# The low halves' placements go out from ScalarE's queue instead of GpSimd's: an eight-core attention and channel-mix layer

## The chip, the cores and the metric

The kernel runs on all 8 cores of one Trainium2 chip, four on each of its two dies. Every core runs the same program on its own slice of the data, and no core waits for another. A core has TensorE (matrix products and transposes), VectorE, ScalarE, GpSimd and SyncE, each of which takes its instructions strictly in order; they meet through semaphores. Each engine used here to start DMA transfers (SyncE, ScalarE, GpSimd) has a queue of its own for them. The metric is the device time of the slowest core in microseconds.

## The reference

One layer on 4096 tokens of 256 channels: causal attention with 16 heads of 16 channels, then a gated channel mix that looks one token back.

```python
def layer(x):                                   # x: (1, 4096, 256)
    x = x + attn(layernorm(x))
    return x + ffn(layernorm(x))

def attn(x):                                    # 16 heads, d_k = 16
    q, k, v = x @ wq.T, x @ wk.T, x @ wv.T      # split into heads
    scores = q @ k.T / sqrt(d_k)                # per head, causal mask
    return (softmax(scores) @ v) @ wo.T

def ffn(x):
    x_prev = shift_by_one_token(x)
    xr = mu_r * x + (1 - mu_r) * x_prev
    xk = mu_k * x + (1 - mu_k) * x_prev
    r = sigmoid(xr @ W_r.T)
    return r * (square(relu(xk @ W_k.T)) @ W_v.T)
```

## The kernel before

Each core answers for an eighth of the queries, in eight runs of 62 tokens (with one halo token each) and a "mini" run of 16, and works out keys and values for all 4096 tokens. The keys come in eight chunks of 512 tokens (chunk 0 to 7; the queries are a ninth part, "q").

**One chunk.** SyncE loads 512 KB of tokens into `values` (`x_load`). VectorE takes their statistics (`stats`, L796 to L856), GpSimd works out the reciprocal root and scales the tokens (`rstd` L611, `scale` L624). TensorE transposes them (`xturn`, L1043; L1038 for the queries), ScalarE copies the two halves of the result out of PSUM (L694). TensorE multiplies by the weight (`project`, L1059: two steps of four matmuls, one for each half of the output channels). For scores nearly as exact as in float32, a projection is kept as two float16 numbers: ScalarE rounds the bank to the high half (L711 into `hi`), VectorE subtracts that from the bank and so gets the low half (L864 into `lo`, which raises `lo_ready`). Then DMAs move both to their place in `keys` (or `queries`): for each of two groups of heads, 16 partitions take the low half and twice 16 the high half. This is a **placement**, written by `put_band` (L476). In the step `bands` SyncE places the high halves (four DMAs), and GpSimd the low ones (two DMAs), each after a wait for the halves. Chunks 6 and 7 are placed in steps of their own, `band`, paced by the maxima.

**The rest.** TensorE computes scores once for the row maxima (`max`, L1097, with VectorE's reduction L882 to `row_max`), GpSimd splits the negated maxima in parts (`negmax`, L652 to L659), and TensorE turns them (`turn_max`). Scores are then computed again in the other orientation (L1003), ScalarE takes the exponential (L739), TensorE multiplies with the values (`pv`, L1167), and the tail steps normalise, project and mix.

**What sets the order.** A string written out by hand, `ORDER`, deals steps from eight streams into one plan. Each engine walks the same plan from start to end and issues its own share of each step, so two steps' order is the same on all engines, and a wait in one step holds all of that engine's later steps. `own_bank` gives TensorE's steps one of seven PSUM banks in turn in the early part, and waits until the engine that reads the step that had the bank before is done with it. Around the change the plan reads, by streams: `project` 0, `wturn` wv, `ones` 0, **`bands` 0**, `xturn` 1, `stats` 3, `rstd` 3, `scale` 3, `project` 1, `wturn` wq, values and `xturn` q, **`bands` 1**, `xturn` 2, `stats` 4, `project` q, a value, **`bands` q**, `x_load` 5, `project` 2 with values, **`bands` 2**, `xturn` 3, two values, first maxima, `rows_load` 3, `x_load` 6 and 7, `project` 3, **`bands` 3**, a value, `xturn` 4, and so on to **`bands` 5** ahead of `xturn` 6. `x_load` 5 and later stand behind placements of high halves in SyncE's queue.

Of the kernel before, what the change touches and what calls it, by code (L numbers as in the profile page):

```python
# [54 lines left out]
PARTS = 3  # L55
# [167 lines left out]
def attention_mix(nc, a):  # L223
    plan = make_plan()
    number, count, unit_of, units, score_unit, score_steps = {}, {}, {}, [], {}, []
    for step in plan:
        kind = step[0]
# [48 lines left out]
    with ExitStack() as ctx:  # L276
# [117 lines left out]
        lo_ready = sem("lo_ready")  # L394
        hi_mini_ready = sem("hi_mini_ready")
        lo_mini_ready = sem("lo_mini_ready")
# [58 lines left out]
        def halves(which):  # L455

            if which == "q":
                return q_hi[:, :, 0:QM], q_lo[:, :, 0:QM]
            return hi[:, which % HSLOTS], lo[:, which % HSLOTS]
# [110 lines left out]
        @block.gpsimd  # L570
        def _(pool):
            nc.gpsimd.memset(half_minus[:], -0.5).then_inc(ones_ready, 1)
            nc.gpsimd.memset(pow_by[:, 0:2], -0.5).then_inc(ones_ready, 1)
            nc.gpsimd.memset(pow_by[:, 2:4], 0.5).then_inc(ones_ready, 1)
            nc.gpsimd.memset(pow_by[:, 4:5], -0.5).then_inc(ones_ready, 1)
            nc.gpsimd.memset(pow_by[:, 5:6], 0.5).then_inc(ones_ready, 1)
            nc.gpsimd.memset(ones[:], 1.0).then_inc(ones_ready, 1)
            pool.wait_ge(ones_ready, 6)
            for e in range(2):
                pool.dma_start(tri[64 * e:64 * e + RUN], a["tri"]).then_inc(consts_loaded, 16)  # L580
                pool.dma_start(eye_big[64 * e:64 * e + RUN], a["eye_big"]).then_inc(consts_loaded, 16)
            pool.dma_start(eye_h[:], a["eye_h"]).then_inc(consts_loaded, 16)

            for step in plan:
                kind = step[0]
                if step == ("wstat", "wk"):
                    pool.wait_ge(pow_in_ready, 1)
                    nc.gpsimd.tensor_tensor(pow_out[:, 0:4], pow_in[:, 0:4], pow_by[:, 0:4], ALU.pow)\
                        .then_inc(pow_ready, 1)
                elif kind == "beta":  # L590
                    pool.wait_ge(pow_in_ready, 2)
                    nc.gpsimd.tensor_tensor(pow_out[:, 4:6], pow_in[:, 4:6], pow_by[:, 4:6], ALU.pow)\
                        .then_inc(pow_ready, 1)
                elif kind == "ones":

                    j = step[1]
                    pool.wait_ge(work_ready, unit_of["xturn", min(j + 1, NT - 1), NC - 1] + 1)
                    chunk = values[:, TB * VB * j:TB * VB * (j + 1)].rearrange("p (n v) -> p n v", v=VW)
                    last = nc.gpsimd.memset(chunk[:, :, DK:VW], 1.0)
                    if j == NT - 1:  # L600
                        last = nc.gpsimd.memset(values[:, KB * VB:], 1.0)
                    last.then_inc(ones_ready, 1)
                elif kind == "rstd":
                    which = step[1]
                    pool.wait_ge(stats_ready, number["stats", which] + 1)
                    if which == "q":
                        spans = [(P, KB, KB + QT), (RS, KB + QT, KB + QT + 1)]
                    else:
                        spans = [(P, TB * which, TB * (which + 1))]
                    for p, i0, i1 in spans:  # L610
                        last = nc.gpsimd.tensor_tensor(rstd[0:p, i0:i1], var_eps[0:p, i0:i1], half_minus[0:p, 0:i1 - i0],  # L611
                                                       ALU.pow)
                    last.then_inc(rstd_ready, 1)
                elif kind == "scale":
                    which = step[1]
                    pool.wait_ge(rstd_ready, number["rstd", which] + 1)
                    if which == "q":
                        pool.wait_ge(xqp_loaded, 16)
                        tiles = [(P if i < QT else RS, KB + i, xqp[:, i]) for i in range(QT + 1)]
                    else:  # L620
                        pool.wait_ge(x_loaded[which], 16)
                        tiles = [(P, TB * which + k, x_in[:, which, k]) for k in range(TB)]
                    for p, i, src in tiles:
                        last = nc.gpsimd.tensor_scalar(src[0:p], src[0:p], rstd[0:p, i:i + 1], 1.0, ALU.mult, ALU.mult)  # L624
                    last.then_inc(scaled, 1)
                elif kind == "bands":
                    which = step[1]
                    pool.wait_ge(lo_ready, number["project", which, 1] + 1)
                    if which == "q":
                        pool.wait_ge(lo_mini_ready, 1)  # L630
                    put_band(pool, which, 1 if which == "q" else PARTS - 1, True)
                elif kind == "band" and step[2] == PARTS - 1:
                    _, which, band, e = step
                    pool.wait_ge(lo_ready, number["project", which, 1] + 1)
                    pool.wait_ge(max_done, maxima_before[step])
                    put_band(pool, which, band, True, (e,))
                elif kind == "stats2":
                    t = step[1]
                    p = tokens_of(t)
                    pool.wait_ge(var2_ready, number[step] + 1)  # L640
                    nc.gpsimd.tensor_tensor(ve2[0:p, 1, t:t + 1], ve2[0:p, 0, t:t + 1], half_minus[0:p, 0:1], ALU.pow)\
                        .then_inc(rstd2_ready, 1)
                elif kind == "negmax":
                    _, R, g = step
                    slot = unit(R, g) % MAX_SLOTS
                    pool.wait_ge(neg_ready, unit(R, g) + 1)
                    if R:
                        pool.wait_ge(max_turned_ready, unit(R - 1, g) + 1)
                    columns = [main_parts(slot)] + ([mini_parts(slot)] if R == 0 else [])
                    parts, scaled_parts = ([(neg_max[:, slot, n, :, 0:2] if i == 0 else neg_max[:, slot, n, :, 2],  # L650
                                             [to[:, :, m] for m in range(2)]) for i, to in enumerate(columns)] for n in range(2))
                    nc.gpsimd.tensor_scalar(neg_max[:, slot, 1, :, 0:len(runs_of(R))], neg_max[:, slot, 0, :, 0:len(runs_of(R))], 1 / BIG, 1.0, ALU.mult, ALU.mult)\  # L652
                        .then_inc(max_high_ready, 1)
                    for negated, (high, _) in parts:
                        last = nc.gpsimd.tensor_scalar(high, negated, 1 / BIG, 1.0, ALU.mult, ALU.mult)
                    last.then_inc(max_high_ready, 1)
                    pool.wait_ge(max_high_ready, 2 * (unit(R, g) + 1))
                    for scaled_max, (high, low) in scaled_parts:
                        last = nc.gpsimd.tensor_tensor(low, scaled_max, high, ALU.subtract)  # L659
                    last.then_inc(max_parts_ready, 1)  # L660
                elif step in masked_through:
                    _, R, g, b, h = step
                    s = number[step]
                    pool.wait_ge(probs_ready, s + 1)
                    for kb, at, first in BLOCKS[R][b]:
                        for n in range(2):
                            if kb == own_block(2 * R + n + 1):
                                at += RC * n - first
                                own = probs[0:RUN, s % PSLOTS, :, at:at + RC]
                                nc.gpsimd.affine_select(own, own, [[0, 2], [1, RC]], ALU.is_ge, 0.0, base=-1, channel_multiplier=-1)\  # L670
                                    .then_inc(probs_masked, 1)
                elif kind == "late_load":
                    pool.wait_ge(v_ready, FREED_CHUNKS * TB)
                    nc.gpsimd.memset(mix_old[:, :, :, 0:1], 0.0).then_inc(old_zero, 1)

        @block.scalar
        def _(act):
            act.dma_start(eye[:], a["eye"]).then_inc(eye_loaded, 16)
            for step in plan:
# [26 lines left out]
                elif kind == "project":  # L706
                    _, which, oc = step
                    act.wait_ge(work_ready, u + 1)
                    if oc == 0:
                        free_halves(act, which)  # L710
                    nc.scalar.copy(halves(which)[0][:, oc], bank).then_inc(hi_ready, 1)  # L711
                elif kind == "project_mini":
                    act.wait_ge(work_ready, u + 1)
                    nc.scalar.copy(q_hi[:, :, QM:QS], bank[:, 0:2 * RS].rearrange("p (o t) -> p o t", o=2)).then_inc(hi_mini_ready, 1)
# [619 lines left out]
```

## Time and profile before

| | us |
|---|---|
| three timed runs | 330.65, 331.83, 341.85 |
| their median | 331.83 |
| the profiled execution | 329.26 |
| its span on the slowest core (core 0) | 327.5 |
| spans of all 8 cores | 325.2 to 327.5 |
| TensorE busy, of the span | 305.8 (93%) |
| VectorE busy | 246.3 (75%) |
| ScalarE busy | 217.7 (66%) |
| GpSimd busy | 73.2 (22%) |

The profile is of one execution on its slowest core; times inside it count from the span's start. The profiled execution's own time lies 1.8 us above its span, and the median of the runs 2.6 us above the profiled execution. Engines overlap, so the busy times don't add up to the span: what sets the end is read from the chain of waits, followed back from the last instruction.

### The profile page before, as it was taken

What the parts mean: (1) busy time and instruction counts of PE and PEld (TensorE: products, weight loads), DVE (VectorE), ACT (ScalarE), POOL (GpSimd) and SP (SyncE); (2) the same over time, 40 slices, a digit from 0 to 9 for tenths busy, and PEclk for the clock granted to TensorE, in tenths of its full rate; (3) what the DMA queues carried; (4) which work ended last, traced back from release to release, by engine and by line L of the source; (5) the groups of instructions that cost most, each with busy time, mean ns of one, the idle gap of its engine ahead of it and who ended that gap; (6) DMA issues with size and microseconds to landing.
All of it is one profiled execution on the core that took longest, in us unless ns stands there. A gap on an engine that the chain in (4) does not pass through costs nothing.

```text
span 327.5 us, 15200 instructions; the slowest of 8 cores (325.2 to 327.5 us)
## 1 busy us (share of the span) xinstructions
PE 305.8 (93%) x6796; PEld 216.0 (66%) x6796; DVE 246.3 (75%) x538; ACT 217.7 (66%) x317; POOL 73.2 (22%) x213
## 2 busy tenths in 40 slices
PE   8889999499998999999999999999999999999895
PEld 8536666265676676666675677677776677676673
DVE  3797254898977689698988979997998998971022
ACT  1345343043777777574985878878888888889932
POOL 5289434363123121102100202110100102020010
PEclk9999999799999999999999999999999999999999
DMA  6986799866018000001101000000000000000000
GB/s 187 270 198 123 119 175 167 99 101 96 20 49 185 27 5 25 4 2 35 53 4 36 21 26 19 3 4 5 14 11 3 19 6 4 4 2 21 4 2 19
DMA packets 10066, 17.76 MB, mean 54 GB/s; under 512 B 2202, under 2 KB 5226, under 8 KB 9978
## 3 DMA queue, kind: packets, MB, share of 16 engines
q1 hardware_dynamic: 8832, 14.23, 20.0%
q0 software_dynamic: 1024, 2.47, 5.1%
q8 instruction: 54, 0.88, 1.1%
q14 instruction: 12, 0.10, 0.1%
q10 hardware_dynamic: 144, 0.07, 0.1%
HBM read 9.02 MB, written 0.53 MB: 29 GB/s over the span
## 4 chain that ended last, share of the span: by engine, by line
PE 51%; DVE 27%; DMA 8%; issue 6%; ACT 4%; SPq 2%; POOL 1%; POOLq 0%; ACTq 0%; DVEq 0%
DVE row_max L882 20%; PE ctx_ps L1167 14%; PE banks L1097 10%; PE banks L1003 7%; PE banks L1059 5%; PE banks L1079 5%; DMA values<-core_x 5%; DMA early<-core_wv 4%; ACT probs L739 3%; PE banks L1215 3%; DVE bn L796 2%; PE banks L1234 2%; PE banks L1043 1%; PE banks L1110 1%; DVE shared L938 1%
## 5 line engine op out<-in xcount | busy, mean ns | idle before, releaser
L882 DVE TENSOR_REDUCE row_max<-banks 128x1 f32<-128x512 f32 x288 | 179.1, 683 | 23.7 <-PE banks L1097 17.2
L739 ACT ACTIVATE probs<-banks,pow_out 128x1008 f32<-128x1008 f32 (+3 forms) x164 | 161.7, 1036 | 25.9 <-PE banks L1003 24.0
L1097 PE MATMUL banks<-keys,queries 59*64 59x512 f16 (+3 forms) x704 | 91.5, 360 | 7.2 <-DVE row_max L882 5.6
L1167 PE MATMUL ctx_ps<-probs,values 128*32 128x126 f32 (+1 forms) x2656 | 82.1, 264 | 1.3 <-issue 1.3
L1003 PE MATMUL banks<-queries,keys 59*64 59x126 f16 (+1 forms) x2656 | 76.2, 215 | 1.4 <-ACT probs L739 1.4
L1167 PEld LDWEIGHTS ctx_ps<-probs,values 128*32 128x32 f32 x2656 | 62.9, 109 | 14.3 <-issue 10.6
L1003 PEld LDWEIGHTS banks<-queries,keys 59*64 59x64 f16 x2656 | 57.9, 106 | 9.7 <-ACT probs L739 3.5
L1097 PEld LDWEIGHTS banks<-keys,queries 59*64 59x64 f16 x704 | 30.2, 105 | 37.2 <-DVE row_max L882 23.4
L670 POOL TENSOR_SCALAR_AFFINE_SELECT probs<-probs 62x126 f32<-62x126 f32 x64 | 18.8, 294 | 129.0 <-ACT probs L739 128.8
L1079 PE MATMUL banks<-wvT,shared 128*128 128x256 f32 x128 | 33.9, 392 | 0.2 <-DVE row_max L882 0.2
L1059 PE MATMUL banks<-shared,wkT 128*128 128x512 f32 x64 | 31.6, 628 | 1.8 <-ACT shared L694 1.5
L711 ACT CAST halves<-banks 128x512 f16<-128x512 f32 x16 | 9.4, 586 | 31.4 <-PE banks L1059 31.4
L1079 PEld LDWEIGHTS banks<-wvT,shared 128*128 128x128 f32 x128 | 22.5, 190 | 7.6 <-issue 3.8
L705 ACT COPY values<-banks 128x256 f32<-128x256 f32 x32 | 11.9, 375 | 16.4 <-PE banks L1079 12.8
L1059 PEld LDWEIGHTS banks<-shared,wkT 128*128 128x128 f32 x64 | 11.9, 198 | 14.0 <-issue 10.7
L796 DVE BATCH_NORM_STATS2 bn<-values 128x6 f32<-128x256 f32 x32 | 11.2, 410 | 8.6 <-DMA values<-core_x 8.6
L864 DVE TENSOR_TENSOR halves<-banks,halves 128x512 f16<-128x512 f32 x16 | 10.7, 685 | 7.6 <-ACT halves L711 7.6
L652 POOL TENSOR_SCALAR neg_max<-neg_max 128x4 f32<-128x4 f32 (+1 forms) x16 | 3.3, 204 | 56.5 <-DVE neg_max L889 56.5
L611 POOL TENSOR_TENSOR rstd<-var_eps,half_minus 128x4 f32<-128x4 f32 (+1 forms) x10 | 9.8, 980 | 20.2 <-DVE var_eps L856 18.7
L897 DVE RECIPROCAL recip<-banks 126x16 f32<-126x16 f32 (+3 forms) x7 | 1.6, 226 | 16.3 <-PE banks L1183 16.3
L624 POOL TENSOR_SCALAR values<-values,rstd 128x256 f32<-128x256 f32 x28 | 13.0, 483 | 0.7
L476 POOL DMA_DIRECT2D keys<-halves x16 | 8.8, 548 | 17.1 <-DVE row_max L882 9.7
(122 smaller groups left out, 246.7 us busy)
## 6 DMA issues: line engine op xcount, KB each, us to landing
values<-core_x SPq DMA_DIRECT2D x8, 512.0 KB, 14.2
keys<-halves SPq DMA_DIRECT2D x32, 128.0 KB, 4.8
keys<-halves POOLq DMA_DIRECT2D x16, 128.0 KB, 5.2
keys<-core_key_rows SPq DMA_DIRECT2D x16, 88.0 KB
shared<-core_xqp SPq DMA_DIRECT2D x1, 640.0 KB, 9.3
queries<-ctx_sb SPq DMA_DIRECT2D x4, 144.0 KB, 4.9
queries<-max_turned SPq DMA_DIRECT2D x32, 1.0 KB
shared<-core_xq SPq DMA_DIRECT2D x4, 126.0 KB
```

The lines of the kernel that those rows point to most:

```text
L624: last = nc.gpsimd.tensor_scalar(src[0:p], src[0:p], rstd[0:p, i:i + 1], 1.0, ALU.mult, ALU.mult)
L670: nc.gpsimd.affine_select(own, own, [[0, 2], [1, RC]], ALU.is_ge, 0.0, base=-1, channel_multiplier=-1)\
L705: nc.scalar.copy(dst, bank[:, 0:D].rearrange("p (h d) -> p h d", d=DK)).then_inc(v_ready, 1)
L739: nc.scalar.activation(probs[:, s % PSLOTS, :, 0:w], scores[:, 2 * (s % 2):2 * (s % 2) + 2, 0:w], ACT.Exp, scale=pow_out[:, 5:6]).then_inc ...
L796: last = nc.vector.bn_stats(bn[0:p, i], src)
L864: nc.vector.tensor_tensor(low[:, oc], bank, high[:, oc], ALU.subtract).then_inc(lo_ready, 1)
L882: nc.vector.reduce_max(row_max[:, slot, e, n, c:c + 1], bank, AXX).then_inc(max_done, 1)
L1003: last = nc.tensor.matmul(out[head_rows(half, 64), e, at:at + TQ - first], keys_of(g, h, e, P * kb + 64 * half, 64), by_run(queries_of(g, ...
L1059: last = nc.tensor.matmul(bank, wT[name][:, c, P * oc:P * (oc + 1)], xqT[:, c, 0:QM] if which == "q" else xT[:, which, c], start=(c == 0), ...
L1079: last = nc.tensor.matmul(bank[:, 0:D], xT[:, j, c, P * k:P * (k + 1)], wT["wv"][:, c], start=(c == 0), stop=(c == NC - 1))
L1097: last = nc.tensor.matmul(bank[head_rows(x, 64), at:at + w], queries_of(g, x, e, slice(RS * r, RS * (r + 1))), keys_of(g, x, e, T * c, w), ...
L1167: last = nc.tensor.matmul(ctx_ps[32 * i:32 * i + 32, first:TQ], values[:, v0:v0 + 32], probs[:, slots[x], e, at:at + TQ - first], start=(k ...
```

## The change

The six lines of the step `bands` leave GpSimd's walk through the plan and stand, with the same waits and the same two DMAs, in ScalarE's. SyncE's high halves, chunks 6 and 7 and all arithmetic stay as they are. The step keeps its place in the plan, so on each engine its place among the steps is given. Lines between the two places move up by six in the changed file (ScalarE's copy L694 is L688 there, L711 is L705, L705 is L699).

```diff
@@ -623,12 +623,6 @@
                     for p, i, src in tiles:
                         last = nc.gpsimd.tensor_scalar(src[0:p], src[0:p], rstd[0:p, i:i + 1], 1.0, ALU.mult, ALU.mult)
                     last.then_inc(scaled, 1)
-                elif kind == "bands":
-                    which = step[1]
-                    pool.wait_ge(lo_ready, number["project", which, 1] + 1)
-                    if which == "q":
-                        pool.wait_ge(lo_mini_ready, 1)
-                    put_band(pool, which, 1 if which == "q" else PARTS - 1, True)
                 elif kind == "band" and step[2] == PARTS - 1:
                     _, which, band, e = step
                     pool.wait_ge(lo_ready, number["project", which, 1] + 1)
@@ -709,6 +703,12 @@
                     if oc == 0:
                         free_halves(act, which)
                     nc.scalar.copy(halves(which)[0][:, oc], bank).then_inc(hi_ready, 1)
+                elif kind == "bands":
+                    which = step[1]
+                    act.wait_ge(lo_ready, number["project", which, 1] + 1)
+                    if which == "q":
+                        act.wait_ge(lo_mini_ready, 1)
+                    put_band(act, which, 1 if which == "q" else PARTS - 1, True)
                 elif kind == "project_mini":
```

The first place is ScalarE around the first of the moved steps. Before, from chunk 0's transposes to the copy of the turned query weight (`wkT`, `wvT`, `wqT` are the turned weights, `shared` the transposed tokens):

```order
L694 COPY shared<-banks 128x512 [waits work_ready] x2
L711 CAST halves<-banks 128x512 [waits work_ready] x2
L686 COPY wvT<-banks 128x512 [waits work_ready]
L694 COPY shared<-banks 128x512 [waits work_ready] x2
L711 CAST halves<-banks 128x512 [waits work_ready] x2
L686 COPY wqT<-banks 128x512 [waits work_ready]
```

The same stretch of ScalarE in the changed kernel:

```order
L688 COPY shared<-banks 128x512 [waits work_ready] x2
L705 CAST halves<-banks 128x512 [waits work_ready] x2
L680 COPY wvT<-banks 128x512 [waits work_ready]
L476 DMA keys<-halves 16x4x1024 [waits lo_ready]
L476 DMA keys<-halves 16x4x1024
L688 COPY shared<-banks 128x512 [waits work_ready] x2
L705 CAST halves<-banks 128x512 [waits work_ready] x2
```

Two DMAs, the first with a wait for VectorE's `lo_ready`, now stand between the copy of `wvT` and the copies of chunk 1's transposes.

The second place is GpSimd from the scaling of chunk 2 on. Before:

```order
L624 TENSOR_SCALAR values<-values,rstd 128x256 [waits x_loaded2,rstd_ready]
L624 TENSOR_SCALAR values<-values,rstd 128x256 x3
L599 MEMSET values 128x64 [waits work_ready]
L476 DMA keys<-halves 16x4x1024 [waits lo_ready]
L476 DMA keys<-halves 16x4x1024
L611 TENSOR_TENSOR rstd<-var_eps,half_minus 128x4 [waits stats_ready]
```

And in the changed kernel:

```order
L624 TENSOR_SCALAR values<-values,rstd 128x256 [waits x_loaded2,rstd_ready]
L624 TENSOR_SCALAR values<-values,rstd 128x256 x3
L599 MEMSET values 128x64 [waits work_ready]
L611 TENSOR_TENSOR rstd<-var_eps,half_minus 128x4 [waits stats_ready]
L624 TENSOR_SCALAR values<-values,rstd 128x256 [waits x_loaded3,rstd_ready]
```

The two DMAs and their wait are gone between the memset for chunk 0 (`ones`) and `rstd` of chunk 3. On GpSimd the step stood behind the scaling of the queries and of chunk 2; ScalarE has no share in those.

The third place is ScalarE around the last moved step, chunk 5's. Before:

```order
L711 CAST halves<-banks 128x512 [waits high_placed3,low_placed3,work_ready]
L711 CAST halves<-banks 128x512 [waits work_ready]
L694 COPY shared<-banks 128x512 [waits work_ready]
L724 COPY max_turned<-banks 4x384 [waits m_loaded0,work_ready]
L694 COPY shared<-banks 128x512 [waits work_ready]
```

In the changed kernel:

```order
L705 CAST halves<-banks 128x512 [waits high_placed3,low_placed3,work_ready]
L705 CAST halves<-banks 128x512 [waits work_ready]
L476 DMA keys<-halves 16x4x1024 [waits lo_ready]
L476 DMA keys<-halves 16x4x1024
L688 COPY shared<-banks 128x512 [waits work_ready]
L724 COPY max_turned<-banks 4x384 [waits m_loaded0,work_ready]
L688 COPY shared<-banks 128x512 [waits work_ready]
```

Here the DMAs come between chunk 5's casts and the copies of chunk 6's transposes and of a turned maximum.

## Rows read from the trace of the kernel before

**Rows 1.** The page: DMA share in 40 slices (tenths); the chain's shares by engine.
```profile
DMA  6986799866018000001101000000000000000000
...
PE 51%; DVE 27%; DMA 8%; issue 6%; ACT 4%; SPq 2%; POOL 1%; POOLq 0%; ACTq 0%; DVEq 0%
```

**Rows 2.** The chain of waits, 0 to 90 us: start us, us, engine, tile, line.
```profile
23.52 0.60 DVE halves L864
...
24.26 0.63 PE banks L1023 x4
...
29.86 3.44 PE banks L1059 x8
...
39.39 0.59 ACT halves L711
...
43.72 14.91 DMA values<-core_x
...
77.78 3.67 PE banks L1059 x8
```

**Rows 3.** ScalarE's timeline, 18 to 37 us: start, us, operation, idle before and releaser.
```profile
18.27 0.59 ACT L686 COPY wvT<-banks 128x512 f32<-128x512 f32 x1 [0.40 <-PE banks L1023]
19.00 1.07 ACT L694 COPY shared<-banks 128x512 f32<-128x512 f32 x2
...
27.48 0.37 ACT L705 COPY values<-banks 128x256 f32<-128x256 f32 x1 [1.97 <-POOL values L599]
...
36.81 0.59 ACT L711 CAST halves<-banks 128x512 f16<-128x512 f32 x1 [1.34 <-PE banks L1059]
```

**Rows 4.** VectorE's timeline: chunk 0's low halves, chunk 6's statistics.
```profile
23.45 1.27 DVE L864 TENSOR_TENSOR halves<-banks,halves 128x512 f16<-128x512 f32 x2
...
58.66 1.41 DVE L796 BATCH_NORM_STATS2 bn<-values 128x6 f32<-128x256 f32 x4 [5.77 <-DMA values<-core_x]
```

**Rows 5.** TensorE's timeline, around 20 us and around 60 us.
```profile
18.30 1.09 PE L1043 MATMUL banks<-eye,values 128*128 128x128 f32 x8
20.12 3.70 PE L1059 MATMUL banks<-shared,wkT 128*128 128x512 f32 x8 [0.72 <-ACT shared L694]
...
61.33 0.35 PE L1097 MATMUL banks<-keys,queries 59*64 59x128 f16 x6 [3.86 <-DVE row_max L882]
...
62.52 3.33 PE L1059 MATMUL banks<-shared,wkT 128*128 128x512 f32 x4
```

**Rows 6.** Issues of DMAs: queues' timelines; GpSimd's placements (ns min/median/max); their group (busy, mean, idle before).
```profile
0.79 0.48 SPq L514 DMA_DIRECT2D early<-core_wk  x1
0.79 0.43 ACTq L678 DMA_DIRECT2D eye<-core_eye  x1
24.47 2.48 SPq L476 DMA_DIRECT2D keys<-halves  x4
L476 POOL DMA_DIRECT2D keys<-halves x16: 512/530/603, 27.3 to 203.0; - x16
...
L476 POOL DMA_DIRECT2D keys<-halves x16 | 8.8, 548 | 17.1 <-DVE row_max L882 9.7 <-DVE halves L864 6.9 <-issue 0.5
```

**Rows 7.** TensorE by windows: stretch, its length, busy (count), granted clock, DMA share, GB/s.
```profile
62.00:63.00 1.00, 0.94 (x9) 0.50 0.83 100
...
65.00:66.00 1.00, 1.00 (x4) 0.86 0.06 12
```

**Rows 8.** Timelines of ScalarE and VectorE around chunk 5's halves.
```profile
74.62 0.59 ACT L711 CAST halves<-banks 128x512 f16<-128x512 f32 x1 [1.13 <-PE banks L1059]
...
75.63 0.47 ACT L724 COPY max_turned<-banks 4x384 f16<-4x384 f16 x1
76.58 0.59 ACT L694 COPY shared<-banks 128x512 f32<-128x512 f32 x1 [0.48 <-PE banks L1043]
...
75.24 0.69 DVE L864 TENSOR_TENSOR halves<-banks,halves 128x512 f16<-128x512 f32 x1 [0.46 <-ACT halves L711]
```

**Rows 9.** The eight loads of 512 KB into `values`, issue to landing.
```profile
DMA to landing us min/median/max: 5.7/14.2/20.3
```

## The prediction

> **What bounds the kernel now.** I read the chain of waits first, then the timelines of the engines on it where the moved step stands, then the clock. The chain's shares [rows 1] give TensorE 51%, VectorE 27%, GpSimd 1% and ScalarE 4%: the engine that loses work was not on the path, and the one that gets it is on it only by what it hands to TensorE. So the question is less how long the DMAs take to issue than what stands behind them in ScalarE's queue. The chain between 0 and 90 us [rows 2] goes through VectorE until its subtraction of chunk 0's low half (23.52), then TensorE from 24.26 on, without a gap, to ScalarE's cast of chunk 2 at 39.39, SyncE's issues, the load issued at 43.72 that lands 14.91 us later, to chunk 6's statistics at 58.66 [rows 4], and on through VectorE and TensorE. What the reader is to see: only about half a microsecond lies between TensorE's project of chunk 1, which starts at 20.12 and takes 3.70 [rows 5], and the 24.26 at which the chain goes on on TensorE.
>
> **What is removed.** Fourteen issues on GpSimd (two for each of chunks 0 to 5 and for the queries) of 530 ns [rows 6], 7.4 us in all. GpSimd is 1% of the chain [rows 1], and the one wait for it near the first of them is ScalarE's 1.97 us before it copies a value at 27.48 [rows 3]; that was for the memset ahead of the placement, and TensorE ran on meanwhile, having other banks. Worth nothing. Nobody but the maxima waits for the placed halves, so an earlier landing gains nothing either.
>
> **What is added: chunk 0.** On ScalarE the step follows the copy of `wvT`, which ends at 18.27 + 0.59 = 18.86 [rows 3]. VectorE's low halves of chunk 0 stand behind the statistics of the queries and of chunk 2 and end at 23.45 + 1.27 = 24.72 [rows 4]. Nothing in VectorE's work up to there needs what ScalarE does after 18.86, so that time stays. ScalarE is held until 24.72 and then issues two DMAs. Bounds for one: 0.43 (ScalarE's only issue now) and 2.48 / 4 = 0.62 (SyncE's, of the same form) [rows 6]; I take 0.62, the same form. So ScalarE goes on at 24.72 + 0.05 + 1.24 = 26.0 instead of 19.00 [rows 3]: **7.0 us** late.
>
> Behind it stand the copies of chunk 1's transposes, and `project` 1 on TensorE needs both. TensorE takes its steps in order, so the turn of wq, values and the queries' transposes queue up too. `project` 1 starts at 27.1 instead of 20.12. TensorE ended its transposes at 18.30 + 1.09 = 19.4 [rows 5], so it stands idle for 7.7 us. Here the granted clock comes in. After an idle of 3.86 us [rows 5] it stood at 0.50, that is 1.2 GHz, and was back at 2.4 GHz between 65 and 66 us, where the window's mean is 0.86 [rows 7], about 4 us after work began at 61.33. Four matmuls of `project` took 3.33 us there, against 3.70 for eight at 20.12 [rows 5]. Four microseconds at half clock cost **2.0 us**. Bounds: 0, if the clock were not lowered, and 3.7, if all eight matmuls of `project` 1 ran at half clock.
>
> Off this goes the slack: `project` 1 ended at 20.12 + 3.70 = 23.82 [rows 5] and TensorE went on at 24.26 [rows 2], because the bank of the next step was freed by the low half of chunk 0. That is 0.44. So TensorE's work from 24.26 on is 7.0 + 2.0 - 0.44 = **8.6 us** late.
>
> Does it stay? TensorE ran from 24.26 to the cast at 39.39 without a gap [rows 2], so nothing is made up there. Chunk 2's cast releases SyncE's high halves, and behind those in the same queue stand the loads of chunks 6 and 7; so the load issued at 43.72 goes out 8.6 us later. It took 14.91 us [rows 2] because the DMA engines are nearly full, 0.7 to 0.9, in the slices from 33 to 65 us [rows 1], with the queries' halves, three loads and the halves of chunks 2 and 3, all of which are issued behind the same delayed projections. I let the whole pile shift and keep 14.91. After 58.66 no term of the chain hangs on a fixed time, so the 8.6 goes to the end.
>
> **What is added: chunks 1 to 4 and the queries.** Here ScalarE comes to the step when the low halves are done or nearly so, and pays 1.24 us, for chunks 3 and 4 a short wait besides. Each is hidden at first sight. Chunk 1's lies before the copies of chunk 2's transposes, which TensorE needs only after `project` q, 3.44 us long [rows 2]. The queries' lies in the 1.34 us for which ScalarE waits before the next cast [rows 3]. Chunk 2's and 3's delay transposes whose projections come after several values and maxima, and chunk 3's ends well before the wait for chunk 6 at 58.66. Chunk 4's has two values, a turn and six maxima between it and `project` 5. Price 0; each costs 1.24 if its cover is gone, which the upper end takes in for one of them.
>
> **What is added: chunk 5.** The low half ends at 75.24 + 0.69 = 75.93 [rows 8]. Two issues bring ScalarE to 77.2. Then come the copy of a transpose (0.59), of a turned maximum (0.47) and of the second transpose (0.59) [rows 8], together to 78.85; now that last copy starts at 76.58 and ends at 77.17. `project` 6 needs it and starts at 77.78, on the chain [rows 2]. So 78.85 + 0.05 - 77.78 = **1.1 us**, with the bounds 0 (if the maxima ahead of it hold TensorE as long) and 1.7.
>
> **The sum.** 8.6 + 1.1 = 9.7 us on the profiled execution's 329.26: 339.0. The median of the runs is 331.83, 2.6 above the profiled execution, and the lowest run 330.65 is 1.4 above it; I add 2.0, the middle: **341.0**, 9.7 above 331.3, or 2.9%.
>
> **The rivals.** *The load's landing takes up the delay.* If chunk 6's load is bound by the traffic around it and not by when it is issued, it lands at 58.66 all the same, and VectorE's wait before it covers the delay. The deciding point is how fast a load can land: 14.91 - 8.6 = 6.3 us after its issue. The fastest of eight took 5.7 [rows 9], so it can be. Against it: that one was the first of all, on empty queues, and here the traffic ahead of the load shifts with it. VectorE's wait for the landing begins after the maxima of the first unit, which are delayed too, so not all is covered: at most the 5.77 us that VectorE now waits [rows 4], which leaves 8.6 - 5.8 + 1.1 = 3.9, so 335.2, not slower by what can be told apart.
>
> *Two queues share what issues them.* ScalarE's issue at 0.79 took 0.43 beside SyncE's of 0.48 at the same instant [rows 6]: neither looks drawn out. Against that row stands a rule of the Trainium skill (Perfetto Trace Analysis, DMA Instruction — HWDGE): the hardware block that makes the descriptors is shared by the sequencers that use it and locked for one DMA at a time. At chunk 5 SyncE issues four placements of high halves from the moment of the cast, so ScalarE's two would take turns with them and cost 2.5 us instead of 1.24: 1.25 more on the path, 342.3. At chunk 0 SyncE has nothing to issue and nothing changes.
>
> *ScalarE is not held.* If the wait were taken by the queue and not by the engine, ScalarE would pay little more than nothing, TensorE would run as before, and the time would stay at 331.3. What speaks for the other: GpSimd, with the same code, stood idle for 17.1 us ahead of its sixteen issues into `keys`, most of it until VectorE's reductions and low halves ended [rows 6]: there the engine itself was held.
>
> *The old queue was slow.* The Trainium skill (SBUF — State Buffer, Who interferes with whom) says that GpSimd cannot write descriptors while VectorE holds the SBUF port that they share, and that a DMA from ScalarE's queue is free of it. By that rule low halves would land sooner and the kernel could gain. The trace doesn't bear it out: GpSimd's sixteen issues into `keys` took 512 to 603 ns each [rows 6], none drawn out. Where the waits are for rounding and not for placement it gains nothing, some 331.
>
> **How the numbers follow.** About 2%, 6.6 us, is what a measurement of this kernel tells from no change. Forecast (331.3 + 9.7, with the clock's and chunk 5's bounds from 339 to 343): 0.68, of which 0.60 above 2%. Shared issue: 0.10, slower. The load takes it up: 0.14, the same. Not held, or an old queue that was slow: 0.08, of which 0.03 faster. So slower 0.70, same 0.27, faster 0.03. The range reaches down to 335.5, which leaves out the last two cases but for partial cover by the load, and up to 345.0 (the forecast with the clock at its upper bound, shared issue and one lost cover: 341.0 + 1.7 + 1.25 + 1.2).
>
> **What would show it.** In the changed profile ScalarE's first two placements should stand at about 24.8, with an idle of near 6 us before them that VectorE's L864 ends; the copies behind them at 26.0; `project` 1 at 27.1 after 7.7 us of idle on TensorE, with the granted clock at 0.5 for about 4 us; the load of chunk 6 issued at about 52.3 and landing near 67; `project` 6 about 9.7 us later than now. I am wrong if ScalarE's copies start near 19 us, if TensorE makes the delay up before 45 us, or if chunk 6 lands before 62.

## The result and the profile after

The changed kernel took 342.84, 341.63, 352.15 and 355.15 us, median **347.5 us**; the kernel before, measured beside it, 330.65, 331.83, 341.85 and 343.78, median 336.84. Two of the four runs of each kernel are 3 to 4% longer than its others, in the changed kernel with two cores of one die at a lower clock (0.90 to 0.91): the ratio leaves them out, the medians do not. It also counts two more runs of the changed kernel, 339.83 and 341.71. The ratio is **1.031, with a 95% interval of 1.0226 to 1.0394**: slower, by 2.3 to 3.9%. The prediction was 341.0 us in a range of 335.5 to 345.0, so the median lies 2.5 us above the range, while the forecast's 9.7 us (2.9%) lies inside the interval.

The profiled execution (342.84 us) has spans of 330.2 to 341.1 us. Core 4 is the slowest here; before, it was core 0, with 327.5. Rows of core 0 therefore stand beside those of before, and core 4's page and chain by themselves. The page after has the same rows as [rows 1], the share of DMA in 40 slices and the chain's shares by engine:

```profile
DMA  7964569966601800000110000000000000000000
...
PE 53%; DVE 25%; DMA 8%; issue 5%; ACT 5%; SPq 2%; ACTq 1%; POOL 1%; POOLq 0%; DVEq 0%
```

ScalarE's queue (ACTq), 0% before, is 1% of the chain. That looks harmless, and it misleads: the chain counts how long the issues took, not how late they came. Core 4's chain of waits (start us, us, what), which answers to [rows 2], shows where they stand:

```profile
23.89 1.20 DVE halves L864 x2
...
25.11 0.66 ACTq L476
25.77 0.03 issue
25.80 0.61 ACTq L476
26.41 0.04 issue
26.45 1.08 ACT shared L688 x2
27.53 0.04 issue
27.58 6.68 PE banks L1059 x8
...
48.97 0.59 ACT halves L705
...
53.55 14.76 DMA values<-core_x
...
87.13 0.55 ACTq L476
87.68 0.04 issue
87.72 0.83 ACTq L476
...
90.43 3.63 PE banks L1059 x8
```

Before, VectorE's subtraction released TensorE, which went on 0.14 us later, at 24.26. Now it releases ScalarE's two issues, these the copies of chunk 1's transposes, and these `project` 1, which stood outside the chain and takes 6.68 us on this core. Chunk 5's placement has entered the chain as well (87.13). In between, the long transfer is still there at nearly its old length, 14.76 against 14.91 us.

The timelines of core 0 (start, us, operation, idle before and releaser) answer to [rows 3] and [rows 5]; first ScalarE, then TensorE:

```profile
18.11 0.59 ACT L680 COPY wvT<-banks 128x512 f32<-128x512 f32 x1 [0.73 <-PE banks L1023]
24.59 1.29 ACTq L476 DMA_DIRECT2D keys<-halves  x2
25.92 1.07 ACT L688 COPY shared<-banks 128x512 f32<-128x512 f32 x2 [7.22 <-issue]
...
47.72 0.59 ACT L705 CAST halves<-banks 128x512 f16<-128x512 f32 x1 [1.34 <-PE banks L1059]
...
85.42 1.42 ACTq L476 DMA_DIRECT2D keys<-halves  x2
```

```profile
18.61 1.09 PE L1043 MATMUL banks<-eye,values 128*128 128x128 f32 x8 [0.53 <-POOL values L624]
27.05 5.95 PE L1059 MATMUL banks<-shared,wkT 128*128 128x512 f32 x8 [7.35 <-ACT shared L688]
...
80.34 3.70 PE L1059 MATMUL banks<-shared,wkT 128*128 128x512 f32 x8
...
87.52 0.40 PE L1097 MATMUL banks<-keys,queries 59*64 59x512 f16 x2 [0.93 <-ACT shared L688]
88.65 3.70 PE L1059 MATMUL banks<-shared,wkT 128*128 128x512 f32 x8
```

ScalarE's copies start 6.92 us later than before (19.00, now 25.92), `project` 1 6.93 us later (20.12, now 27.05), and it takes 2.25 us longer. The cast of chunk 2 comes 8.33 us later (39.39, now 47.72). From `project` 5 to `project` 6 it was 6.90 us (70.88 to 77.78) and is 8.31.

The load of chunk 6 and VectorE's statistics behind it on core 0, as in [rows 4]:

```profile
52.29 0.69 SPq L524 DMA_DIRECT2D values<-core_x  x1
```

```profile
66.90 1.40 DVE L796 BATCH_NORM_STATS2 bn<-values 128x6 f32<-128x256 f32 x4 [5.22 <-DMA values<-core_x]
```

The load goes out 8.6 us later (43.72, now 52.29) and its data are used 8.24 us later: almost nothing was taken up. The granted clock of core 0's TensorE by windows (stretch, its length, busy time and count of each engine, granted clock, DMA share, GB/s), as in [rows 7]:

```profile
20.00:24.00 4.00, 0.00 (x0) 0.00 (x0) 3.90 (x16) 0.00 (x0) 3.73 (x7) 0.67 0.81 194
24.00:28.00 4.00, 0.95 (x1) 0.50 (x2) 2.57 (x10) 1.07 (x2) 3.90 (x8) 0.50 0.43 116
28.00:32.00 4.00, 4.00 (x7) 1.63 (x6) 0.52 (x1) 0.59 (x1) 1.99 (x5) 0.55 0.02 7
32.00:36.00 4.00, 4.00 (x24) 3.17 (x23) 2.49 (x10) 2.40 (x5) 0.00 (x0) 1.00 0.20 61
```

TensorE did nothing from 20 to 24 us, the clock stood at 0.50 (1.2 GHz) when `project` 1 began, and was back at 1.00 (2.4 GHz) by 32 us.

The two halves of the change are visible in the page's DMA issues (KB each, us to landing): twelve DMAs of low halves on ScalarE's queue in this list (the queries' two are not in it), four left on GpSimd's, for chunks 6 and 7.

```profile
keys<-halves ACTq DMA_DIRECT2D x12, 128.0 KB, 5.9
...
keys<-halves POOLq DMA_DIRECT2D x4, 128.0 KB, 4.2
```

### The profile page after: what moved, and what is told of

It reads as the page before. It is cut to its first block, busy times and chain, and to the rows that moved or that the text cites. A ratio compares the mean times of both kernels' runs of the same rounds, so it can differ in the third digit from the quotient of the medians.

```text
span 341.1 us, 15200 instructions; the slowest of 8 cores (330.2 to 341.1 us)
## 1 busy us (share of the span) xinstructions
PE 314.6 (92%) x6796; PEld 219.7 (64%) x6796; DVE 246.4 (72%) x538; ACT 217.2 (64%) x317; POOL 65.4 (19%) x199
## 4 chain that ended last, share of the span: by engine, by line
PE 53%; DVE 25%; DMA 8%; issue 5%; ACT 5%; SPq 2%; ACTq 1%; POOL 1%; POOLq 0%; DVEq 0%
DVE row_max L882 18%; PE ctx_ps L1167 13%; PE banks L1097 10%; PE banks L1059 8%; DMA values<-core_x 8%; PE banks L1003 7%; PE banks L1079 5%; PE banks L1215 3%; ACT probs L739 3%; DVE bn L796 2%; PE banks L1234 2%; PE banks L1043 1%; DVE shared L938 1%; PE banks L1110 1%; ACTq L476 1%
## 5 line engine op out<-in xcount | busy, mean ns | idle before, releaser
L1097 PE MATMUL banks<-keys,queries 59*64 59x512 f16 (+3 forms) x704 | 93.3, 363 | 7.6 <-DVE row_max L882 4.5
L1167 PEld LDWEIGHTS ctx_ps<-probs,values 128*32 128x32 f32 x2656 | 62.8, 109 | 14.5 <-issue 10.7
L1059 PE MATMUL banks<-shared,wkT 128*128 128x512 f32 x64 | 37.7, 732 | 6.2 <-ACT shared L688 6.0
L1079 PE MATMUL banks<-wvT,shared 128*128 128x256 f32 x128 | 34.7, 399 | 0.2 <-DVE row_max L882 0.2
L705 ACT CAST halves<-banks 128x512 f16<-128x512 f32 x16 | 9.4, 585 | 36.2 <-PE banks L1059 36.2
L1059 PEld LDWEIGHTS banks<-shared,wkT 128*128 128x128 f32 x64 | 14.0, 231 | 21.9 <-issue 13.4
L699 ACT COPY values<-banks 128x256 f32<-128x256 f32 x32 | 11.9, 376 | 17.9 <-PE banks L1079 15.4
L864 DVE TENSOR_TENSOR halves<-banks,halves 128x512 f16<-128x512 f32 x16 | 10.8, 687 | 16.5 <-ACT halves L705 16.5
L688 ACT COPY shared<-banks 128x512 f32<-128x512 f32 x16 | 8.9, 588 | 8.7 <-issue 4.4
```

Of the source, the lines that this page charges most:

```text
L699: nc.scalar.copy(dst, bank[:, 0:D].rearrange("p (h d) -> p h d", d=DK)).then_inc(v_ready, 1)
L864: nc.vector.tensor_tensor(low[:, oc], bank, high[:, oc], ALU.subtract).then_inc(lo_ready, 1)
L1059: last = nc.tensor.matmul(bank, wT[name][:, c, P * oc:P * (oc + 1)], xqT[:, c, 0:QM] if which == "q" else xT[:, which, c], start=(c == 0), ...
L1079: last = nc.tensor.matmul(bank[:, 0:D], xT[:, j, c, P * k:P * (k + 1)], wT["wv"][:, c], start=(c == 0), stop=(c == NC - 1))
L1097: last = nc.tensor.matmul(bank[head_rows(x, 64), at:at + w], queries_of(g, x, e, slice(RS * r, RS * (r + 1))), keys_of(g, x, e, T * c, w), ...
L1167: last = nc.tensor.matmul(ctx_ps[32 * i:32 * i + 32, first:TQ], values[:, v0:v0 + 32], probs[:, slots[x], e, at:at + TQ - first], start=(k ...
```

## The experiments

The theory: nearly all of the loss is chunk 0's placement, and of that the wait which holds ScalarE ahead of chunk 1's copies, not the DMAs that it issues. The rivals: the issues themselves, two queues that share what issues them; the clock; chunk 5's placement; the later load. Ratios are to the kernel before, with a 95% interval, and all were taken beside runs of that kernel: 326.86 to 330.99 us with the first four kernels, 331.05 to 334.11 with chunk 5 alone, chunk 0 later and the two with the load first, 327.90 to 332.23 with the last four; so a difference of a per cent between groups means little; starts of steps in the trace, given as medians over the eight cores, are surer. They hold an accident too: `project` 0, ahead of every edit, takes 5.3 to 6.7 us instead of 3.70, at a lowered clock, on none of the cores before and on up to six in other profiles. Before, `project` q starts at 29.5 and `project` 6 at 76.3; in the changed kernel at 37.5 and 86.3.

| kernel | ratio | `project` q | `project` 6 |
|---|---|---|---|
| the change | 1.031 [1.0226, 1.0394] | +8.0 | +10.0 |
| chunk 0 back on GpSimd | 1.0107 [0.9982, 1.0231] | -0.3 | -1.65 |
| chunk 0 alone on ScalarE | 1.0294 [1.0198, 1.039] | +8.1 | +8.4 |
| the wait alone | 1.0321 [1.0225, 1.0416] | +7.1 | +7.1 |
| chunk 0 issued later | 0.9991 [0.9912, 1.0069] | +0.8 | -0.6 |

**Chunk 0 back on GpSimd, the others on ScalarE.** Against the changed kernel, first in GpSimd's walk (the body as before), then in ScalarE's:

```diff
+                elif kind == "bands" and step[1] == 0:
...
-                elif kind == "bands":
+                elif kind == "bands" and step[1] != 0:
```

> The change, but chunk 0's placement stays on GpSimd's queue; the other twelve issues are on ScalarE's. If ScalarE's hold at chunk 0 is the cause, 8.6 of the some 10 us go and only chunk 5's term is left: 1 to 1.5 us over the kernel before, about 332.5, the same within 2%. If it is the price of the issues, 14 of 0.62 us on an engine that hands on to TensorE, twelve fourteenths stay: about 8.8 us over.

`project` q is back in its place, and with it most of the loss. The rest, 1.07%, cannot be told from none. A surprise: the load of chunk 6 landed 10.9 to 11.6 us after its issue, instead of 12.8 to 14.9 before, which put `project` 5 some 3 us earlier; and then `project` 6 ran partly at half clock on five cores, as on core 0:

```profile
65.93 3.70 PE L1065 MATMUL banks<-shared,wkT 128*128 128x512 f32 x8
74.25 5.40 PE L1065 MATMUL banks<-shared,wkT 128*128 128x512 f32 x8
```

**Chunk 0 alone on ScalarE, the others on GpSimd.** Against the kernel before, first in GpSimd's walk, then in ScalarE's (with the same waits and DMAs):

```diff
-                elif kind == "bands":
+                elif kind == "bands" and step[1] != 0:
...
+                elif kind == "bands" and step[1] == 0:
```

> The kernel before with chunk 0's placement alone moved to ScalarE's queue. If the hold is the cause: 8.5 to 9 us over the kernel before, project 1 on TensorE starting at about 27 after more than 7 us of idle. If the issues are: two of fourteen, 1.2 to 1.5 us over.

Two of the fourteen moved DMAs give 1.0294, close to all that the change costs. `project` 1 starts at 25.7 to 27.8 us and takes 5.2 to 6.8.

**The wait alone.** All placements stay on GpSimd; ScalarE only waits at chunk 0's place for the low halves, and issues nothing.

```diff
+                elif step == ("bands", 0):
+                    act.wait_ge(lo_ready, number["project", 0, 1] + 1)
```

> The kernel before, all placements on GpSimd; ScalarE only waits for chunk 0's low half at the place of the moved step and issues nothing. If the order of waiting is the cause: the hold to about 24.7 stays and the two issues (1.24 us) go, so project 1 starts near 25.8 and the time is some 7.3 us over the kernel before. If the issues are the cause: no difference.

ScalarE and, from the row of L1061 on, TensorE, on core 0:

```profile
17.45 0.59 ACT L686 COPY wvT<-banks 128x512 f32<-128x512 f32 x1
23.93 1.07 ACT L694 COPY shared<-banks 128x512 f32<-128x512 f32 x2 [5.90 <-DVE halves L866]
```

```profile
25.05 5.45 PE L1061 MATMUL banks<-shared,wkT 128*128 128x512 f32 x8 [6.02 <-ACT shared L694]
```

The releaser that the changed kernel's row hid behind "issue" is named here: VectorE's low halves. A wait that moves no byte costs 1.0321, and 7.1 us at `project` q, 0.9 less than the change, whose two issues take 1.3. The ratio is as high as the change's, but the runs of before beside it were some 3 us shorter; by the steps the wait is 7.1 of the 10.0 us at `project` 6. **This settles the main cause**: the wait, not the DMAs.

**Chunk 0 issued later.** All fourteen on ScalarE, chunk 0's two DMAs at chunk 1's place in the plan, where its low halves are long done.

```diff
-                elif kind == "bands":
+                elif kind == "bands" and step[1] != 0:
...
+                    if which == 1:
+                        put_band(act, 0, PARTS - 1, True)
```

> The change, but ScalarE issues chunk 0's placement at the place of chunk 1's, where the low halves have long been done: all fourteen issues stay on ScalarE's queue, none is held for long. If the hold is the cause: 1 to 1.5 us over the kernel before (chunk 5), or 2.5 if the two issues more ahead of chunk 2's transposes are not hidden. If the issues, or ScalarE's queue as such, are: about 10 us over, like the change.

On core 0 ScalarE's copies and `project` 1 stand as before, and the four DMAs follow one another without a wait for VectorE:

```profile
19.71 1.07 ACT L688 COPY shared<-banks 128x512 f32<-128x512 f32 x2
...
29.60 0.67 ACTq L476 DMA_DIRECT2D keys<-halves  x1
...
30.30 1.92 ACTq L476 DMA_DIRECT2D keys<-halves  x3
```

```profile
20.83 3.70 PE L1061 MATMUL banks<-shared,wkT 128*128 128x512 f32 x8 [0.73 <-ACT shared L688]
```

0.9991: the same queue and the same DMAs, one step later, cost nothing in sum. Chunk 5's delay is still in it (`project` 6 follows `project` 5 by 8.31 us on core 0), but the load of chunk 6 landed 10.5 to 12.7 us after its issue, and `project` 5 starts 1.9 us earlier than before in the median. It also answers the rival that the old queue was slow: with all fourteen issues off GpSimd's queue there is no gain at the end.

**The clock.** Idle matmuls whose output nobody reads were put ahead of `project` 1, to keep TensorE busy while it waits: first 40, then 26.

```diff
+                    if step == ("project", 1, 0):
+                        for _ in range(40):
+                            nc.tensor.matmul(ctx_ps[:, 0:P], ones[:], ones[:], start=True, stop=True)
```

> The change, with 40 matmuls of no use (into a bank not yet used) on TensorE between chunk 1's transposes and project 1, so that TensorE is not idle while ScalarE is held. If the clock has the share that the sum gave it: project 1 takes 3.7 us instead of 5.9 and the time is some 2 us under the change's, 8 over the kernel before. If the eight matmuls were slow for another reason, the clock row stays and the time is the change's.

Mis-sized: they took about 9 us, not the 6.6 meant, and held `project` 1 themselves until 28.93 on core 0. 1.0391 [1.0308, 1.0475] says nothing of the clock's share. With 26:

> As the streaming run before, with 26 of the idle matmuls instead of 40: there they took 8.93 us and held project 1 themselves until 28.9 (core 0), at full clock and 3.44 us long. Twenty-six should end near 26, before ScalarE's copies. If the clock has its share: project 1 starts near 27, takes 3.4 to 3.7 us, and TensorE is 2 us or a little more ahead of the change from there on, so some 8 us over the kernel before. If the clock does not matter to the end: the same time as the change, about 10 over.

```profile
19.70 5.97 PE L1055 MATMUL ctx_ps<-ones 128*128 128x128 f32 x52
27.24 3.70 PE L1062 MATMUL banks<-shared,wkT 128*128 128x512 f32 x8 [1.57 <-ACT shared L688]
...
35.98 3.60 PE L1062 MATMUL banks<-early,wqT 128*128 128x512 f32 x8
```

(Each float32 matmul leaves two records, so the eight of a `project` are four matmuls.) The granted clock of core 0 is 1.00 from 20 to 36 us, `project` 1 takes 3.70 instead of 5.95 us at nearly the same start, and `project` q begins at 35.98 instead of 38.03: at that place the clock is worth 2 us. The end does not show it: 1.0398 [1.0314, 1.0482], 339.86 to 342.18 us beside 338.71 to 341.13 for the unchanged change on the same chip.

The traces show where the 2 us go. `project` 6 still has them: it starts 5.5 us later than before in the median over the cores, in the unchanged change on that chip 7.6. `project` 7 no longer does: 8.8 and 8.7 us later. In between, around 110 us, TensorE stands idle for 1.3 to 4.4 us at one place (before, 1.3 at most), and the clock is at 0.50 for 3.2 to 9.8 us in all on every core. Core 1, the slowest (a row of TensorE, then a window as above):

```profile
114.96 0.85 PE L1170 MATMUL ctx_ps<-probs,values 128*32 128x63 f32 x20 [4.02 <-issue]
```

```profile
115.00:120.00 5.00, 5.00 (x62) 3.54 (x64) 0.74 (x3) 1.81 (x5) 0.57 (x3) 0.50 0.02 4
```

What TensorE waits for there the profile does not name. From the start of `project` 7 to the end it is 198.0 to 200.1 us on every core of all fourteen profiles, so what is late there is late at the end.

**Chunk 5 alone on ScalarE**, the others on GpSimd; in ScalarE's walk:

```diff
+                elif kind == "bands" and step[1] == 5:
```

> The kernel before with chunk 5's placement alone on ScalarE's queue. By the sum 1.1 us over the kernel before; by what the changed trace of core 0 shows between project 5 and project 6, 1.4. If that term was hidden after all: 0. All lie within 2%; the row of project 6 against project 5 decides (6.90 us apart before, 8.31 in the change).

1.0084 [1.0029, 1.0139], that is 2.8 us (1.0 to 4.6). Not all of it need be the placement's: in the profile `project` 5, ahead of it, is already 1.1 us late in the median. ScalarE, then TensorE, on core 0:

```profile
77.04 1.43 ACTq L476 DMA_DIRECT2D keys<-halves  x2
78.51 0.59 ACT L694 COPY shared<-banks 128x512 f32<-128x512 f32 x1 [2.22 <-PE banks L1103]
```

```profile
71.97 3.70 PE L1065 MATMUL banks<-shared,wkT 128*128 128x512 f32 x8
...
79.15 0.40 PE L1103 MATMUL banks<-keys,queries 59*64 59x512 f16 x2 [0.94 <-ACT shared L694]
...
80.28 3.70 PE L1065 MATMUL banks<-shared,wkT 128*128 128x512 f32 x8
```

From `project` 5 to `project` 6 8.31 us, as in the change, against 6.90 before: 1.4 us. On three other cores `project` 6 itself took 5.0 to 5.4 us at a clock partly at 0.50. Where the clock falls beside it, the small delay comes with up to 1.7 us more; that it is what makes the clock fall is not shown.

**The load of chunk 6 first.** In the kernel before, without the change, its issue was moved ahead of the placements of chunk 2's high halves, to see whether what the path waits for at 58.66 us can be had sooner. In a second kernel the load of chunk 7 was moved as well (four steps, 92 to 89, instead of two).

```diff
+    letters = list("".join(ORDER))
+    for at in (88, 87):
+        letters.insert(67, letters.pop(at))
```

> The kernel before, with chunk 6's load (and the mask rows ahead of it) issued right behind chunk 5's, before chunk 2's high halves: a test of the rival that this load's landing is set by the traffic and not by its issue, and a try for a better kernel. If the issue sets it: it goes out near 38 instead of 43.7 and lands some 5 us sooner, TensorE's idle of 3.9 us and the lowered clock behind it go, 4 to 6 us under the kernel before. If the traffic sets it: it lands at 57 to 58 all the same and the time is the same.

> As the one before, with chunk 7's load moved up as well: if chunk 6 comes sooner, chunk 7's statistics are the next to wait for their load (it landed at 65.2 before and was read at 67.1). If that wait would come up, this kernel is another 1 to 3 us faster; if the first maxima then wait for the queries' placement behind the loads, it is slower than the kernel with chunk 6 alone.

Both missed: 1.0117 [1.0049, 1.0185] and 1.021 [1.0153, 1.0267]. The load was no longer waited for, but the placements behind it were. The first kernel's slowest core, TensorE, at the first maxima that read chunk 2:

```profile
61.72 0.56 PE L1100 MATMUL banks<-keys,queries 59*64 59x128 f16 x12 [6.30 <-DMA keys<-halves]
```

In the second kernel the same row waits 10.23 us on its slowest core. Of the 4.5 and 8.1 us by which `project` 6 is late in the two profiles, though, 2.2 and 2.3 stand at `project` 1 already, ahead of the moved loads. One order of SyncE's queue only exchanges one wait for another.

**Two attempts at a kernel better than both.** Chunks 0, 1, q and 2 on ScalarE with chunk 0's late, 3 to 5 on GpSimd; and all on ScalarE, with 3, 4 and 5 too at places where nothing is held. GpSimd's walk in the first, ScalarE's in the second:

```diff
+                elif kind == "bands" and step[1] in (3, 4, 5):
...
+            after_step = {("turn_max", 0, 0): 3, ("value", 4, 0): 4, ("xturn", 6, 1): 5}
```

> A try for a better kernel, and a test of what made chunk 6's load land sooner in three experiments (10.5 to 12.7 us after its issue where the low halves went out from ScalarE, 12.8 to 14.9 where they went out from GpSimd). Low halves of chunks 0 (at chunk 1's place), 1, 2 and of the queries on ScalarE, those of 3, 4 and 5 on GpSimd as before. If the queue of the queries' and chunk 2's low halves sets the load's time: it lands in 10.5 to 11.5 us, TensorE's wait for it shrinks from 3.9 to about 1 us, chunk 5's term is gone, and the kernel is 2 to 5 us under the kernel before. If chunk 3's low half sets it: 12.8 to 14.9 us, and the same time as before.

> All fourteen placements on ScalarE's queue, but each at a place where its low half is long done and no copy of transposes waits behind it: chunk 0 at chunk 1's place, 3 after the first turned maximum, 4 after a value of chunk 4, 5 after chunk 6's transposes. If the change lost by its places in ScalarE's order and not by the queue: chunk 6's load lands in 10.5 to 11.5 us, project 6 follows project 5 by 6.9 us as before, and the kernel is 2 to 5 us under the kernel before. If the queue as such costs: at or over the kernel before.

0.9994 [0.9914, 1.0073] and 1.0038 [1.0005, 1.0071]: no gain. The two are alike, 328.0 to 330.3 and 328.4 to 329.7 us. VectorE's statistics of chunk 6 on core 0 of the second start 1.3 us earlier than before, and `project` 6 at 72.1 to 75.6 us over the cores, with 76.3 the median before:

```profile
57.34 1.41 DVE L805 BATCH_NORM_STATS2 bn<-values 128x6 f32<-128x256 f32 x4 [1.68 <-DMA values<-core_x]
```

At `project` 7 1.5 us of it are left in the median, and the slowest core's span is 326.9 us where it was 327.5. A gain of that size the ratios cannot tell from none.

**The change again**, beside the last three.

> The change itself once more, beside the three others on one chip: 1.031 of the kernel before, about 10 us over it, by every theory; the size to which the streaming run is compared, and a second measurement of the prediction's 9.7 us.

1.0363 [1.0284, 1.0441]: slower on this chip too. Here chunk 6's load landed 10.8 to 11.5 us after its issue (core 0: issued at 52.48, used at 63.76), unlike in the first profile of the same code, where it took 11.5 to 14.8. So `project` 6 is 7.6 us late instead of 10.0; at `project` 7 it is 8.7; in between the clock fell on five cores.

## Why the prediction was right or wrong

**The step that failed is the last of the sum**, "I add 2.0, the middle", by which the forecast passed from the profiled execution's 329.26 us to the median of the runs. Measured, the median of before lies 336.84 - 329.26 = 7.6 us above it, not 2.0. That is 5.6 of the 6.5 us by which 347.5 misses 341.0; the rest, some 1 us, is the size of the change, 10.7 us between the medians where 9.7 was put. Two of the runs of before lie around the 331.3 that was put (330.65, 331.83) and two 10 to 13 us above it (341.85, 343.78); the forecast had the 341.85 in its own table and gave it no weight. The range had room for the unknown sizes of the change, up to 345.0, and none for its base. On which side the median of four would fall was luck, and no reason for the base stood in the sum. The other steps, one by one:

- **ScalarE is held by chunk 0's low halves** (7.0 us late): 6.92 us. That it is the wait, the run with the wait alone shows.
- **`project` 1** at 27.1 after 7.7 us of idle: 27.05 after 7.35.
- **The clock**, 2.0 with bounds of 0 and 3.7: 2.25 on core 0, and 1.5 to 3.0 over the cores. The term was right at its place, and it goes on to `project` 6; the run that took it away lost the gain again ahead of `project` 7.
- **The slack and the shift**, 8.6 late from there: 8.33 at the cast of chunk 2, 8.6 at the load's issue, 8.24 at the statistics of chunk 6.
- **From there to `project` 5**, put at nothing: 1.2 us more on core 0. The clock stood at 0.50 behind chunk 6's load before, too, but now for longer, as four records of a value show, before and after:

```profile
65.69 1.03 PE L1079 MATMUL banks<-wvT,shared 128*128 128x256 f32 x4
```

```profile
74.33 1.85 PE L1079 MATMUL banks<-wvT,shared 128*128 128x256 f32 x4
```

- **Chunks 1 to 4 and the queries at no cost**: on core 0 `project` 2 and `project` 3 are both 8.33 us late, and what comes on top ahead of `project` 5 is the clock's.
- **Chunk 5**, 1.1 with an upper bound of 1.7: mis-sized, within its bounds: 1.4 by the distance of two projections. The run with it alone took 2.8 us (1.0 to 4.6) more; a lower clock in `project` 6 was not thought of. `project` 6 of core 0 is 10.87 us late in all, where 9.7 was put.
- **All cores alike**: the sum followed one core. The median span of the four cores of a die rose by 10.3 and 9.9 us (326.6 to 336.9, 325.8 to 335.7), the slowest core's by 13.6 (327.5 to 341.1), because the spread between cores grew from 2.3 to 10.9 us. On core 4, as on three others, `project` 0 ran mostly at half clock, 6.35 instead of 3.70 us; it stands ahead of the moved steps, so this is an accident of the execution:

```profile
14.57 6.35 PE L1059 MATMUL banks<-shared,wkT 128*128 128x512 f32 x8 [0.67 <-ACT shared L688]
```

Of the rivals, *the load takes it up* did not happen in the first profile but on core 3, whose span is the shortest, 330.2 us, with its load used at 62.02; in the repeat it happened in part: on core 0 the load went out 8.8 us later than before and was used 5.1 us later, at 63.76. It never covered the whole delay. *Two queues share what issues them* was to cost 1.25 us at chunk 5. The two issues there took 0.55 + 0.83 = 1.38 us on core 4 beside SyncE's four, against the 1.24 of the sum: 0.14 more. The Trainium skill (Perfetto Trace Analysis, DMA Instruction — HWDGE) says that what makes the descriptors serves one DMA at a time. The second issue may show that, but it did not cost a turn for each of SyncE's; and over the eight cores ScalarE's 86 issues that overlap one of SyncE's take 0.60 us in the median, the 26 others 0.60 as well. *ScalarE is not held* fell with the wait alone. The same section of the Trainium skill puts the semaphore wait in the issuing sequencer, and says that the DMA engines on this chip do not wait themselves. The 7.22 us ahead of the copies, of which the wait without any DMA shows 5.90, agree with that. *The old queue was slow* fell with the kernel that issues chunk 0's later.

**Still open**: why the load of chunk 6 lands some 3 us sooner in most kernels with the queries' and chunk 2's low halves on ScalarE's queue, what TensorE waits for near 110 us when it comes there early, and why the clock falls on some cores and not on others.

## What to carry to other kernels

Moving a DMA to another engine's queue moves its wait too, and the wait holds that engine's later work: look first at what stands behind it in the new engine's order, and put it after a step that ends later than what it waits for. A share of 1% in the chain can stand for a loss of 3%, so compare the starts of steps between two traces, not only the chain's shares. Forecast the difference and the base apart, and give the base a range of its own.

## What the runs showed of the hardware

- A DMA issue of 16x4x1024 elements took ScalarE 0.61 to 0.66 us at chunk 0 of core 4 (median of all in the change 0.60), about what it takes SyncE (median 0.60 before), and kept it from its copies as long. GpSimd, which issued the same before, needed 0.53.
- With the low halves of the queries and of chunk 2 on ScalarE's queue, the 512 KB load issued next to them on SyncE's landed after 10.5 to 12.7 us in seven profiles, against 12.8 to 14.9 before, with only chunk 0 or only chunk 5 there, and with the wait alone. The first profile of the change, mostly 13 to 14.7, is the exception.
- The same four matmuls of a `project` take 3.70 us at 2.4 GHz and 4.7 to 6.8 us where the granted clock is partly at 0.50. After TensorE's gap of some 0.95 us ahead of `project` 6 this came on some cores and not on others: in the kernel with chunk 5 alone 3.70 us on core 0, 5.40 on core 2.
- From `project` 6 to `project` 7 it is 50.1 to 52.7 us on the 73 cores of these fourteen profiles where the granted clock stayed at 1.00 in between, and 52.3 to 58.0 us on the 39 where it did not.
